# Delta-rule attention on one core: the spread of the state's decays one block step earlier

## The chip, the core and the metric

The kernel runs on one core of one Trainium2 chip. A core has five engines with queues of their own: TensorE (PE in the profile; its weight loads are PEld), VectorE (DVE), ScalarE (ACT), GpSimd (POOL) and SyncE (SP), which issues the DMAs here. They wait for one another by semaphores. The metric is the device time of one execution in microseconds (us).

## The reference, cut to what matters

A sequence of 4096 tokens of width 256 goes through a recurrent attention layer with 8 heads, a residual sum, a layer norm, a mixture of experts and a second norm. The recurrence is what the change touches. For each head it keeps a state of 64 x 128 that decays per value channel and is corrected by the error of a read:

```python
def step(S, ins):
    q_t, k_t, v_t, a_t, b_t = ins
    read = jnp.einsum('bhk,bhkv->bhv', k_t, S)
    err = read - v_t
    S = a_t[:, :, None, :] * S - b_t[:, :, None, None] * k_t[..., None] * err[:, :, None, :]
    o_t = jnp.einsum('bhk,bhkv->bhv', q_t, S)
    return (S, o_t)
```

`a_t` is a sigmoid of a projection of the input, one number for each of 8 x 128 value channels. Before the recurrence q, k and v pass a causal convolution over 4 tokens; after it the outputs are normed, gated and projected.

## The kernel before, in words

The attention part works in 16 tiles of 256 tokens, a tile in 8 **steps** of 32 tokens, a step in 4 **block steps** of 8 tokens (`i` = 0 to 3). So a tile has 32 block steps, which this document calls **slots**, numbered `s` = 0 to 31; slots 0, 4, 8, ... are first block steps, slots 1, 5, 9, ... second ones. All engines run the same list of slots, each in its own queue, in the order in which the code of `body` writes it; nothing is reordered by a scheduler.

The chain that goes from slot to slot is the same each time. DVE solves the 8 tokens of the slot with some nine small instructions that end in the scaled errors `UF` (L894). PE transposes `UF` (`rows`, L625), ACT copies the result to `uT` (L454), PE multiplies it with the cross products of the next block (`block_reads`, L633), and DVE starts to solve the next slot from that (L872). DVE also rescales the rows of `UF` between (L853), which has to wait for the transposes.

Once a step the state is renewed: `update` (L649) on PE in the last block step, `next_state` (L902) on DVE, and `state_reads` (L618) on PE for the step that follows. The decayed old state `SD` (`decayed_state`, L898) is made by DVE in the third block step. For it the decay of the whole step has to stand in the state's own layout, in three moves: `decay_rows` on PE (L604, one transpose of the 8 decay rows from `D0`), `decay_rows` on ACT (L450, their copy to `ddT`), and `decay_bc` on PE (L610, four products with a selector that spread them over PSUM bank 0). `D0` comes from POOL's `prefixes` (L302) and bank 0 is free for it once DVE's `carry` has read it (`xs_in`, L840).

Around this each slot carries a piece of two other tiles. `post_slot` norms, gates and projects the tile before (slots 1 to 20: squares and scaling on ACT at L500 and L501 from PE's L712 and L701, an ACT square root at L509, gates at L515 from PE's L571, PE products L723 and L738). `pre_slot` projects and convolves the tile after (slots 14 to 31: PE projections L571, ACT's last tap L459, DVE's convolution L919, ACT's silu L469, PE's L668, and the decays' sigmoids at L477, in slots 20, 22, 24 and 26). `FILL` and `busy` put products on PE whose result is not used (L639).

In the second block step PE has, in this order, `rows`, one filler, `block_reads`, `decay_bc`, `cross_grams` (L590), the post and pre pieces, and in some slots fillers. ACT waits there for `cross_grams`: its copies of them (L439) are followed by the keys' copies (L403), the tables of the next step (L430 to L432), and its post and pre pieces; the next slot's `uT` copy stands behind all of that.

PE checks for the decay rows (`dd_in`) ahead of the transposes of the second block step:

```python
if i == 0:
    pe.wait_ge(krow_in, n + 1 + CR)
if i == 1:
    pe.wait_ge(dd_in, n + 1 + CR)
```

Of the kernel before, what the change touches and what calls it, by code (L numbers as in the profile page):

```python
# [42 lines left out]
CR = 2  # L43


def attention(nc, io, dram, logits_all):

    ctx = ExitStack()
    with ctx:
# [3 lines left out]
        def sem(name):  # L53
            return ctx.enter_context(nc.semaphore(name))
# [97 lines left out]
        kx_in, qkx_in, gx_in, krow_in, slots_in, tabs_in, dd_in, ut_in = (sem(n) for n in (  # L152
            "kx_in", "qkx_in", "gx_in", "krow_in", "slots_in", "tabs_in", "dd_in", "ut_in"))
        gc_ps, ge_ps, kr_ps, dd_ps, dbc_ps, ut_ps, rh_ps, upd_a_ps, upd_ps, rs_ps = (sem(n) for n in (
            "gc_ps", "ge_ps", "kr_ps", "dd_ps", "dbc_ps", "ut_ps", "rh_ps", "upd_a_ps", "upd_ps", "rs_ps"))
# [25 lines left out]
        def number(st):  # L181
            return st[0] * NS + st[2]

        def tiles(eng, body):
            for t in range(NT):
                body(t, t % 2, t < NT - 1, t > 0)
# [208 lines left out]
        def _(act):  # L395
# [46 lines left out]
            def key_rows(st):  # L442
                n, b = number(st), st[2] % 2
                act.wait_ge(kr_ps, n + 1 + CR)
                act.copy(Krow[:, b], kr_out).then_inc(krow_in, 1)

            def decay_rows(st):
                n = number(st)
                act.wait_ge(dd_ps, n + 1 + CR)
                act.copy(ddT[:, :], dd_out).then_inc(dd_in, 1)  # L450

            def rows(st, i):
# [9 lines left out]
            def silu(u, par, f):  # L462
                act.wait_ge(conv_done, u * 16 + f + 1 + 2)
                if f >= 6:
                    act.wait_ge(beta_used, u * 12 + f - 4 - 1 + 2)
                if 6 <= f < 10:
                    act.wait_ge(key_in, u * PR + f - 5)
                dst = QK[:, par, f, 1, :] if f < PR else sil[:, f % 2, :]
                act.activation(dst, acc[:, f % 2, :], ACT.Silu).then_inc(silu_done, 1)  # L469
# [5 lines left out]
            def forget(u, par, e):  # L475
                act.wait_ge(a_ps, u * H + e // 2 * 2 + 2)
                act.activation(a[:, par, e, :], pc[:, e % 2 * TT:(e % 2 + 1) * TT], ACT.Sigmoid, bias=ba[:, e:e + 1]).then_inc(a_in, 1)  # L477

            def betas(u):
                act.wait_ge(beta_logit, u + 1)  # L480
                act.activation(beta_p[:, :], pc[0:H, TT:2 * TT], ACT.Sigmoid, bias=bb[:, :])
                act.activation(beta[:, :], pc[0:H, TT:2 * TT], ACT.Sigmoid, bias=bb[:, :]).then_inc(beta_sig, 1)

            def pre_slot(u, par, s):
                if s == 17:
                    betas(u)
                if s in (19, 21, 23, 25):
                    forget(u, par, s - 19)
                    forget(u, par, s - 18)
                if 14 <= s < 30:  # L490
                    silu(u, par, s - 14)
                if 19 <= s < 23:
                    key(u, par, s - 15)
                if 13 <= s < 29:
                    last_tap(u, s - 13)
# [27 lines left out]
            def body(tile, par, pre, post):  # L523
                for st, n1, n2, i, s in slots_of(tile, par, pre):
                    rows(st, i)
                    if i == 0:
                        if n1:
                            expand_queries(n1)
                            slots(n1)
                        decay_rows(st)  # L530
                    if i == 1:
                        if n1:
                            cross_grams(n1)
                        if n2:
                            expand_keys(n2)
                        if n1:
                            tables(n1)
                    if i == 2 and n1:
                        key_rows(n1)
                    if post:  # L540
                        post_slot(tile - 1, 1 - par, s - 1)
                    if pre:
                        pre_slot(tile + 1, 1 - par, s - 1)

            act.wait_ge(loaded, 16 * n_loads)
            act.wait_ge(ready_set, 13)
# [11 lines left out]
            tables((0, 0, 0))  # L558
            cross_grams((0, 0, 0))
            key_rows((0, 0, 0))  # L560
            tiles(act, body)
            for s in range(20):
                post_slot(NT - 1, 1, s)

        @block.tensor
        def _(pe):
# [27 lines left out]
            def key_rows(st):  # L594
                n, b = number(st), st[2] % 2
                pe.wait_ge(gx_in, n + 1 + CR)
                for g in range(2):
                    i = tr(kr_out[:, g, :], kx[:, b, 2 * g:2 * g + 2].rearrange("p r g t -> p (r g t)"), ident[:, :])
                i.then_inc(kr_ps, 1)

            def decay_rows(st):
                n, b = number(st), st[2] % 2
                pe.wait_ge(d0_in, n + 1 + CR)
                tr(dd_out, D0[:, b, :, M - 1, CH], ident[:, :]).then_inc(dd_ps, 1)  # L604

            def decay_bc(st):
                n = number(st)
                pe.wait_ge(xs_in, n + 1 + CR)
                for p in range(PR):
                    i = mm(dbc[:, p, :], sel_p[:, p, :], ddT[:, :], start=True, stop=True)  # L610
                i.then_inc(dbc_ps, 1)

            def state_reads(st):
                n, b = number(st), st[2] % 2
                pe.wait_ge(qkx_in, n + 1 + CR)
                pe.wait_ge(st_b, n + CR)
                for p in range(PR):
                    i = mm(bank[0][:, p * P:(p + 1) * P], S[:, p, :], qkx[:, b, p].rearrange("p g x t -> p (g x t)"), start=True, stop=True)  # L618
                i.then_inc(rs_ps, 1)
# [134 lines left out]
            def body(tile, par, pre, post):  # L754
                for st, n1, n2, i, s in slots_of(tile, par, pre):
                    n = number(st)
                    if i == 0:
                        pe.wait_ge(krow_in, n + 1 + CR)
                    if i == 1:
                        pe.wait_ge(dd_in, n + 1 + CR)  # L760
                    if i == 2 and n1:
                        pe.wait_ge(gx_in, n + 2 + CR)
                    if i == 3 and n1:
                        pe.wait_ge(krow_in, n + 2 + CR)
                    rows(st, i)
                    if i < 3:
                        pe.wait_ge(xq_in, n * 3 + i + 3 * CR)
                        if i == 0 and (pre or st[2] < NS - 1):
                            pe.wait_ge(gsm_in, n + 2 + CR)
                        if i == 2 and n2:  # L770
                            block_grams(n2)
                        else:
                            busy(1)
                        block_reads(st, i)
                    else:
                        pe.wait_ge(sd_done, n + 1)
                        mm(upd[:, 0:2, :].rearrange("p a v -> p (a v)"), ident[:, :], wo[:, 0, :], start=True, stop=True)
                        update(st)
                        if n2:
                            pe.wait_ge(gsm_in, n + 3 + CR)  # L780
                            busy(2)
                        if n1:
                            state_reads(n1)
                    if i == 0:
                        decay_rows(st)
                    if i == 1:
                        decay_bc(st)
                        if n1:
                            cross_grams(n1)
                    if i == 2 and n1:  # L790
                        key_rows(n1)
                    if post:
                        post_slot(tile - 1, 1 - par, s - 1, tile + 1)
                    if pre:
                        pre_slot(tile + 1, s - 1, tile - 1 if post else None)
                    if s in FILL and n2:
                        if i < 3:
                            pe.wait_ge(xq_in, n * 3 + i + 1 + 3 * CR)
                        else:
                            pe.wait_ge(gsm_in, n + 3 + CR)  # L800
                        busy(FILL[s])
# [11 lines left out]
            block_grams((0, 0, 1))  # L813
            cross_grams((0, 0, 0))
            key_rows((0, 0, 0))
            state_reads((0, 0, 0))
            tiles(pe, body)
            for s in range(20):
                post_slot(NT - 1, 1, s, NT)
# [752 lines left out]
```

## Time and profile before

| what | number |
|---|---|
| median of 3 runs | 4663.3 us (4653.86 to 4663.92) |
| profiled execution | 4652.21 us, its span 4650.5 us |
| busy, share of the span | PE 86%, DVE 72%, POOL 68%, ACT 40% |
| mean granted TensorE clock | 0.916 of full |
| PE fillers (L639) | 745.5 us busy |
| ACT's wait for the cross products (L439), 500 to 3000 us | 250.0 us in 97 waits |

No engine is busy all the time in the attention part: it is a chain that goes round through DVE, PE and ACT, so what counts is, slot by slot, which of them is late. Such lateness is read from the number in brackets at the end of a row of the timeline: the idle time of the engine before that row, and what ended it.

### The profile page before, as it was taken

To read this page: it belongs to the slowest core of one execution; us is meant where nothing else is said; L and a number is where in the kernel's file an instruction comes from. 1 tells how busy PE (TensorE), PEld (TensorE's weight loads), DVE (VectorE), ACT (ScalarE), POOL (GpSimd) and SP (SyncE) were. 2 spreads that over 40 slices of the span, in tenths; PEclk is the share of its full clock that TensorE was granted. 3 is DMA by queue.
4 is the path that set the end of the run, shared out by engine and by line. 5 is a ranking of instruction groups with operands and counts; after the bars stand their busy time and mean duration, and the time that the engine had idled before them with its cause. 6 is when DMAs were issued, how large, how long until landed. Compare 5 with 4: busy or idle time off the path is not lost. (4 is left out here: it accounts for less than half of the span.)

```text
span 4650.5 us, 65472 instructions
## 1 busy us (share of the span) xinstructions
PE 4020.8 (86%) x20890; PEld 3001.3 (65%) x20890; DVE 3363.6 (72%) x8843; ACT 1881.3 (40%) x4065; POOL 3147.4 (68%) x3640
## 2 busy tenths in 40 slices
PE   4788898888888888888888888888867999999998
PEld 2566565656566565666666565656546888888887
DVE  2577777878777787878777787877745576777767
ACT  3244544535444453535444453544312233333332
POOL 1676766776767677676767677677737667777662
PEclk7699998999989898999989899999868999999999
DMA  4222222232222222322222323232223233333332
GB/s 172 92 80 88 86 83 91 79 98 84 93 85 90 79 95 81 93 87 92 85 89 78 96 78 99 77 100 84 88 83 116 91 122 108 111 120 116 122 94 83
DMA packets 187029, 440.71 MB, mean 95 GB/s; under 512 B 84072, under 2 KB 92648, under 8 KB 176368
## 3 DMA queue, kind: packets, MB, share of 16 engines
q1 hardware_dynamic: 180592, 420.40, 28.0%
q0 software_dynamic: 6144, 16.79, 1.1%
q8 instruction: 137, 2.24, 0.2%
q14 instruction: 156, 1.28, 0.1%
HBM read 394.15 MB, written 42.99 MB: 94 GB/s over the span
## 5 line engine op out<-in xcount | busy, mean ns | idle before, releaser
L639 PE MATMUL bank<-wo,ident 128*128 128x256 f32 x2398 | 745.5, 430 | 33.0 <-DVE XQ L847 32.9
L1442 DVE TENSOR_TENSOR e_hs<-e_g,e_hs 128x512 fp32r<-128x512 f32 x248 | 504.3, 2033 | 170.4 <-ACT e_hs L1326 170.4
L639 PEld LDWEIGHTS bank<-wo,ident 128*128 128x128 f32 x2398 | 468.1, 212 | 141.7 <-DVE XQ L847 50.3
L288 POOL TENSOR_TENSOR R<-R 128x128 f32<-128x128 f32 x128 | 84.1, 657 | 659.8 <-ACT R L423 659.8
L1203 POOL TENSOR_TENSOR e_w<-e_raw,e_one 128x2048 fp32r<-128x2048 f32 x75 | 295.2, 3937 | 254.8 <-PE dn L1283 247.6
L919 DVE SCALAR_TENSOR_TENSOR acc<-bank,taps,acc 128x256 f32<-128x256 f32 x768 | 369.6, 481 | 117.5 <-ACT acc L459 96.5
L454 ACT COPY uT<-bank 128x256 f32<-128x256 f32 x512 | 189.8, 371 | 610.8 <-PE bank L625 610.3
L625 PE MATMUL bank<-ident,UF 128*128 128x128 f32 x1024 | 225.8, 306 | 226.6 <-DVE UF L894 222.4
L1326 ACT CAST e_hs<-e_g 128x512 fp32r<-128x512 f32 x248 | 154.0, 621 | 628.5 <-DVE e_g L1440 628.5
L1264 PE MATMUL up<-e_xs,e_w 128*128 128x512 f32 x992 | 393.8, 397 | 13.4 <-issue 11.7
L633 PE MATMUL bank<-Gx,uT 128*128 128x64 f32 x1536 | 276.1, 307 | 143.5 <-ACT uT L454 136.0
L633 PEld LDWEIGHTS bank<-Gx,uT 128*128 128x128 f32 x1536 | 224.5, 210 | 262.9 <-ACT uT L454 259.3
L1265 PE MATMUL up<-e_xs,e_w 128*128 128x512 f32 x992 | 390.2, 393 | 0.0
L1266 PE MATMUL up<-e_xs,e_w 128*128 128x512 f32 x992 | 389.3, 392 | 0.0
L625 PEld LDWEIGHTS bank<-ident,UF 128*128 128x128 f32 x1024 | 127.7, 155 | 393.8 <-issue 362.9
L1205 POOL TENSOR_TENSOR e_w<-e_raw,e_w 128x2048 fp32r<-128x2048 f32 x75 | 366.8, 4890 | 5.9
L853 DVE TENSOR_TENSOR UF<-UF,bank 128x64 f32<-128x64 f32 (+2 forms) x384 | 109.3, 285 | 287.6 <-PE bank L625 286.9
L334 POOL TENSOR_TENSOR Nq<-Gq,R 128x1024 f32<-128x1024 f32 x128 | 313.9, 2452 | 0.0
L1281 PE MATMUL dn<-e_w,e_hs 128*128 128x256 f32 x992 | 284.0, 286 | 29.5 <-DVE e_hs L1442 28.3
L1440 DVE TENSOR_TENSOR e_g<-e_g,up 128x512 f32<-128x512 f32 x248 | 168.4, 679 | 173.9 <-PE up L1266 172.6
L1283 PE MATMUL dn<-e_w,e_hs 128*128 128x256 f32 x992 | 280.2, 282 | 0.0
L1282 PE MATMUL dn<-e_w,e_hs 128*128 128x256 f32 x992 | 279.6, 282 | 0.0
(221 smaller groups left out, 10792.4 us busy)
## 6 DMA issues: line engine op xcount, KB each, us to landing
Gk<-gram_d SPq DMA_DIRECT2D x128, 1024.0 KB, 6.8
Gq<-gram_d SPq DMA_DIRECT2D x128, 1024.0 KB, 9.0
e_raw<-in_w SPq DMA_DIRECT2D x75, 1024.0 KB, 4.9
e_xr<-xg_d SPq DMA_DIRECT2D x23, 512.0 KB, 5.7
yg_d<-e_ys SPq DMA_DIRECT2D x23, 512.0 KB, 6.5
xg_d<-PN SPq DMA_DIRECT2D x15, 768.0 KB, 10.0
xT<-in_xT SPq DMA_DIRECT2D x17, 256.0 KB, 6.2
xt<-in_x SPq DMA_DIRECT2D x16, 256.0 KB, 6.3
```

Source lines behind the costliest of these rows:

```text
L334: tt(Nq[:, b, :, 16:48].rearrange("p n (t j) -> p n j t", t=4), g[:, :, :, 4:8], R9[:, :, 1:9, 5:9], ALU.mult).then_inc(nq_in, 1)
L625: k = tr(ut_out[:, g, :], UF[:, b, 4 * g:4 * g + 4, :].rearrange("p h t -> p (h t)"), ident[:, :])
L633: k = mm(bank[1][:, 64 * g:64 * g + 64].rearrange("p (y t) -> p y t", t=CH), uT[:, g, :], gx[:, g, :, CH * (i + 1):CH * (i + 2)], start=Tr ...
L639: mm(bank[1][:, 256:512], ident[:, :], wo[:, 0, :], start=True, stop=True)
L919: i = stt(acc[:, f % 2, :], pf[f % 2][:, k:k + TT], taps[:, f, k:k + 1], acc[:, f % 2, :], ALU.mult, ALU.add)
L1203: pool.tensor_tensor(w[:, 0, :], raw[b][:, :], one[:, :].to_broadcast([P, DC * FF]), ALU.mult).then_inc(w_hi, 1)
L1205: pool.tensor_tensor(w[:, 1, :], raw[b][:, :], w[:, 0, :].bitcast(F32), ALU.subtract).then_inc(split, 1)
L1264: pe.matmul(ps[:, :], w[:, 0, cols], xs[b][:, 0, c, :], start=c == 0, stop=False)
L1265: pe.matmul(ps[:, :], w[:, 0, cols], xs[b][:, 1, c, :], start=False, stop=False)
L1266: m = pe.matmul(ps[:, :], w[:, 1, cols], xs[b][:, 0, c, :], start=False, stop=c == DC - 1)
L1281: pe.matmul(o, h_hi, w2[i][:, 0, cols], start=f == 0 and q % 2 == 0, stop=False)
L1442: tt(hs[:, f % 3, 1, :], g[:, f % 2, :], hs[:, f % 3, 0, :].bitcast(F32), ALU.subtract).then_inc(lo_in, 1)
```

## The change

Three things move. PE's transpose of the decay rows goes from the first block step of the step that uses them to the end of the last block step of the step before (behind `state_reads`). ACT's copy of them goes from the first block step, behind the copies to `qkx` and `R`, to the end of its last block step in the step before, behind the post and pre pieces. `decay_bc` goes from the second to the first block step, to the place where the transpose stood. PE's wait for the copy moves with it, from the second to the first block step's transposes, in place of a wait for `krow_in`. ACT's copy also waits until the last spread has been made, since `ddT` is one buffer.

```diff
             def decay_rows(st):
                 n = number(st)
                 act.wait_ge(dd_ps, n + 1 + CR)
+                act.wait_ge(dbc_ps, n + CR)
                 act.copy(ddT[:, :], dd_out).then_inc(dd_in, 1)
...
                             slots(n1)
-                        decay_rows(st)
                     if i == 1:
...
                         pre_slot(tile + 1, 1 - par, s - 1)
+                    if i == 3 and n1:
+                        decay_rows(n1)
...
                     if i == 0:
-                        pe.wait_ge(krow_in, n + 1 + CR)
-                    if i == 1:
                         pe.wait_ge(dd_in, n + 1 + CR)
...
                             state_reads(n1)
+                            decay_rows(n1)
                     if i == 0:
-                        decay_rows(st)
+                        decay_bc(st)
                     if i == 1:
-                        decay_bc(st)
                         if n1:
                             cross_grams(n1)
```

For the first step of all, the transpose and the copy are added ahead of the loop.

PE's queue in slots 11 and 12 of a tile, before: the end of slot 11 (from the state reads) and slot 12 down to its first piece of the tile before.

```order
L618 MATMUL bank<-qkx,S 128x128 x4
L723 MATMUL bank<-rowbuf,sel 128x256
L571 MATMUL bank<-xT,wg 128x256 x2
L738 MATMUL bank<-wo,a 128x256 x2
L625 MATMUL bank<-ident,UF 128x128 x2
L639 MATMUL bank<-wo,ident 128x256
L633 MATMUL bank<-Gx,uT 128x64 x2
L604 MATMUL bank<-ident,D 8x128
L723 MATMUL bank<-rowbuf,sel 128x256
```

The same stretch of PE's queue in the changed kernel, whose line numbers are 3 higher here.

```order
L621 MATMUL bank<-qkx,S 128x128 x4
L607 MATMUL bank<-ident,D 8x128
L726 MATMUL bank<-rowbuf,sel 128x256
L574 MATMUL bank<-xT,wg 128x256 x2
L741 MATMUL bank<-wo,a 128x256 x2
L628 MATMUL bank<-ident,UF 128x128 x2
L642 MATMUL bank<-wo,ident 128x256
L636 MATMUL bank<-Gx,uT 128x64 x2
L613 MATMUL bank<-rowbuf,sel 128x128 x4
L726 MATMUL bank<-rowbuf,sel 128x256
```

The transpose (L604, now L607) has gone up to the state reads, and the four products of the spread (now L613) stand where it stood, so everything in slot 12 behind `block_reads` comes after them.

ACT's queue in slots 11 and 12, before: a gate (L515) ends slot 11, and slot 12 begins with the `uT` copy.

```order
L454 COPY uT<-bank 128x256
L515 ACTIVATE sil<-bank 128x256
L454 COPY uT<-bank 128x256
L414 COPY qkx<-QK 64x4x64 x2
L423 COPY R<-a 128x32x8
L450 COPY rowbuf<-bank 8x128
L515 ACTIVATE sil<-bank 128x256
```

The same in the changed kernel (L451 is the copy of the decay rows, L455 that to `uT`).

```order
L455 COPY uT<-bank 128x256
L516 ACTIVATE sil<-bank 128x256
L451 COPY rowbuf<-bank 8x128
L455 COPY uT<-bank 128x256
L414 COPY qkx<-QK 64x4x64 x2
L423 COPY R<-a 128x32x8
L516 ACTIVATE sil<-bank 128x256
```

The copy of the decay rows now ends slot 11 on ACT, behind the gate and ahead of the `uT` copy of slot 12.

## Rows read from the trace of the kernel before

**Rows 1.** Grouped instructions, 500-3000 us: count, busy us, mean ns, idle before, releaser.

```profile
L610 PE MATMUL bank<-rowbuf,sel 8*128 8x128 f32 x768 | 112.8, 286 | 0.0
L439 ACT COPY Gx<-bank 64x256 f32<-64x256 f32 x194 | 71.2, 367 | 251.2 <-PE bank L590 250.0
L450 ACT COPY rowbuf<-bank 8x128 f32<-8x128 f32 x96 | 24.5, 255 | 2.3
```

**Rows 2.** Timeline, tile 6, DVE L853, slots 5, 10, 22, 26, 30: start, length, [idle].

```profile
1400.36 0.29 DVE L853 TENSOR_TENSOR UF<-UF,bank 128x128 f32<-128x128 f32 x1 [0.59 <-PE bank L625]
...
1432.90 0.35 DVE L853 TENSOR_TENSOR UF<-UF,bank 128x192 f32<-128x192 f32 x1 [1.54 <-PE bank L625]
...
1510.64 0.35 DVE L853 TENSOR_TENSOR UF<-UF,bank 128x192 f32<-128x192 f32 x1 [3.98 <-PE bank L625]
...
1537.05 0.35 DVE L853 TENSOR_TENSOR UF<-UF,bank 128x192 f32<-128x192 f32 x1 [1.57 <-PE bank L625]
...
1564.24 0.35 DVE L853 TENSOR_TENSOR UF<-UF,bank 128x192 f32<-128x192 f32 x1 [3.00 <-PE bank L625]
```

**Rows 3.** Timeline, tile 6, PE in slot 9: the spread, then the cross products.

```profile
1428.36 1.15 PE L610 MATMUL bank<-rowbuf,sel 8*128 8x128 f32 x8
1429.44 0.66 PE L590 MATMUL bank<-qkx,kx 128*64 128x128 f32 x8
```

**Rows 4.** Timeline, tile 6, ACT: the copy to uT of slot 6.

```profile
1409.09 0.37 ACT L454 COPY uT<-bank 128x256 f32<-128x256 f32 x1
```

**Rows 5.** Timeline, tile 6, PE: slot 4, then the transposes of slots 5 and 9.

```profile
1396.82 0.27 PE L604 MATMUL bank<-ident,D 128*8 128x128 f32 x1
1396.93 1.03 PE L712 MATMUL bank<-a,cen 128*128 128x256 f32 x4
...
1399.91 0.41 PE L625 MATMUL bank<-ident,UF 128*128 128x128 f32 x2 [0.37 <-DVE UF L894]
...
1426.90 0.41 PE L625 MATMUL bank<-ident,UF 128*128 128x128 f32 x2 [0.42 <-DVE UF L894]
```

**Rows 6.** Timeline, tile 6, slots 4 and 5, DVE and ACT.

```profile
1395.60 0.41 DVE L840 TENSOR_TENSOR XS<-D,bank 128x256 f32<-128x256 f32 x1
...
1398.58 0.38 ACT L500 ACTIVATE acc<-bank 128x256 f32<-128x256 f32 x1 [0.64 <-PE bank L701]
...
1399.54 0.22 DVE L894 TENSOR_TENSOR UF<-bank,TE 128x64 f32<-128x64 f32 x1
...
1400.36 0.37 ACT L454 COPY uT<-bank 128x256 f32<-128x256 f32 x1 [0.39 <-PE bank L625]
```

**Rows 7.** Timeline, tile 6, POOL's prefixes; ACT's first copies of slots 4, 8, 20.

```profile
1380.47 1.12 POOL L302 TENSOR_TENSOR D<-R,D 128x72 f32<-128x72 f32 x3
...
1395.90 0.37 ACT L454 COPY uT<-bank 128x256 f32<-128x256 f32 x1 [0.50 <-PE bank L625]
...
1422.74 0.37 ACT L454 COPY uT<-bank 128x256 f32<-128x256 f32 x1 [1.27 <-PE bank L625]
...
1495.43 0.37 ACT L454 COPY uT<-bank 128x256 f32<-128x256 f32 x1 [0.82 <-PE bank L625]
```

**Rows 8.** Timeline, tile 6, slots 20 and 21: PE, ACT and DVE.

```profile
1496.46 1.89 PE L571 MATMUL bank<-xT,wa 128*128 128x256 f32 x8
...
1497.49 1.28 ACT L477 ACT_TABLE_LOAD   x1
1498.79 0.84 ACT L477 ACTIVATE a<-bank,ba 128x256 f32<-128x256 f32 x2
...
1502.15 1.52 DVE L919 SCALAR_TENSOR_TENSOR acc<-bank,taps,acc 128x256 f32<-128x256 f32 x3 [0.91 <-ACT acc L459]
```

**Rows 9.** Timeline, tile 6, PE's fillers in slot 0.

```profile
1370.58 3.55 PE L639 MATMUL bank<-wo,ident 128*128 128x256 f32 x8 [0.33 <-DVE XQ L847]
```

**Rows 10.** Timeline, tile 6, PE: a projection in slot 21.

```profile
1506.37 2.10 PE L571 MATMUL bank<-xT,wk 128*128 128x259 f32 x4
```

**Rows 11.** Windows, slot 21: PE, PEld, DVE, ACT, POOL busy; PEclk granted; DMA.

```profile
1505.00:1510.00 5.00, 5.00 (x15) 3.28 (x12) 1.48 (x6) 3.66 (x10) 2.95 (x8) 0.50 0.01 2
```

More of the change, by code:

```diff
@@ L560, in _ @@
             key_rows((0, 0, 0))
+            decay_rows((0, 0, 0))
             tiles(act, body)
@@ L815, in _ @@
             key_rows((0, 0, 0))
+            pe.wait_ge(krow_in, 1 + CR)
+            decay_rows((0, 0, 0))
             state_reads((0, 0, 0))
```

## Prediction

> **What bounds the kernel now.** I read the grouped instructions first. From 500 to 3000 us, inside the attention part, no line stands out by its idle time as a bottleneck, but one wait says where to look: ACT stands idle for 250.0 us in front of its copies of the cross products, x194 in pairs, so 2.6 us in each of 97 steps, until PE's L590 comes [rows 1]. In the code only ACT's copies to `qkx` release L590, a slot earlier, and the spread of the decays (L610) stands straight ahead of it. So in the second block step both PE and ACT have a queue that begins with the spread.
>
> Then the timeline, slot by slot, for one tile. DVE's rescaling L853 waits for PE's transposes. Where PE is in time, as in slot 5, that wait is 0.59 us; this is the round trip and no lateness. At the heads of the third block steps it is longer: 1.54 us in slot 10, 3.98 in slot 22, 1.57 in slot 26, 3.00 in slot 30 [rows 2]. There PE ran late through the slot before, the second block step. In slots 2 and 6 the late one is ACT: its copy to uT in slot 6 starts at 1409.09 with no idle in front [rows 4], so ACT came to it straight out of its own queue (where it is in time, as in slot 5, the copy starts at 1400.36, 0.60 us after UF is done at 1399.76, and ACT idles ahead of it [rows 6]). So every second block step, save those hidden behind DVE's norm work (17) and outside the post pieces, is overfull on PE or ACT. First block steps are not: PE waits 0.37 and 0.42 us for UF at the ends of slots 4 and 8 [rows 5].
>
> **What a spread costs on PE.** L610 starts at 1428.36 and L590 behind it at 1429.44 [rows 3]: 1.08 us of PE's queue, though its own row says 1.15, as products overlap. The transpose L604 starts at 1396.82 and the next product at 1396.93 [rows 5]: 0.11 us, with an overlap of 0.16. So the second block step loses 1.08 us on PE, the first gains 1.08 - 0.11 = 0.97, the last gains 0.11. ACT's copy of the rows, 0.26 us [rows 1], moves from the first to the end of the last.
>
> **What is won, per tile**, in the slot that follows each second block step:
> - Slots 2 and 6, where ACT is late: its chain begins with L590, which comes 1.08 earlier, and runs on without idle to the uT copy [rows 4]. 2 x 1.08 = 2.16. What PE and DVE do next there starts from that copy, so nothing else takes its place.
> - Slot 10: 1.54 - 0.59 = 0.95, all of it since 0.95 is under 1.08; slot 14 is like it. 1.90.
> - Slot 22: 3.98 - 0.59 = 3.39 late, so the full 1.08; 2.3 stay.
> - Slot 26: 1.57 - 0.59 = 0.98, of which some 0.2 is that its transposes themselves run slowly; 0.8.
> - Slot 30: 3.00 - 0.59 = 2.4 late in this tile, where slot 29 ran at half clock; in tiles where it did not, less or nothing. I credit half of 1.08, 0.54; bounds 0 and 1.08.
> - Slot 18: DVE's own work is the bound, nothing.
>
> Sum 6.48 us.
>
> **What is lost, per tile:**
> - Slots 9 and 13, PE: slack 0.42 (its idle [rows 5]) + 0.16 overlap = 0.58 against 0.97 more work: 0.39 each, 0.78.
> - Slot 5: PE alone would be 0.97 - 0.53 = 0.44 late. ACT is worse. In slot 4 it waits 0.64 us for PE's products L712, then squares and scales, and ends 0.39 before 1400.36, at 1399.97, 0.21 after UF [rows 6]. With L712 0.97 later it ends 1.18 after UF, and the copy that starts 0.60 after UF now starts about 1.21 after: 0.61.
> - Slots 21 and 25: the decays' sigmoids. PE's projections for them run 1496.46 + 1.89 = 1498.35, and ACT starts its sigmoids at 1498.79, behind its table load [rows 8]. With the spread ahead the projections end at 1499.32, so the sigmoids start 0.56 later. ACT works without idle to the next uT copy from there, and DVE already waits 0.91 us for ACT's last tap (L919). 2 x 0.56 = 1.12.
> - Slot 4, the new wait at the head of a step. ACT's pieces of slot 3 end 0.50 before its copy at 1395.90 [rows 7], so 0.10 after UF. Its new copy starts behind that and, as PE's transpose comes ahead of L712, 0.11 later, and takes 0.26: done 0.47 after UF, the transposes start 0.05 after that instead of 0.15 after UF. 0.38.
> - Other heads: before slot 8 ACT idles 1.27 us, of which 0.6 lie after UF, so it is done 0.67 before UF; before slot 20, 0.82, so 0.22 before [rows 7]. 0.11 + 0.26 fits for slot 8 and is over by 0.15 for slot 20, which DVE covers with the carry products that it has ahead of L853 there. 0.
> - Slot 1: fillers in slot 0 wait 0.33 us for DVE (L847) and take 3.55 us where the clock is half [rows 9], and PE is late there. Where it is full, they fit with the spread ahead. 0.97 - 0.33 = 0.64 in some tiles, 0 in others; I take 0.3.
> - Slots 17 and 29: nothing. Slot 16 is DVE's, and in slot 28 PE waits for the convolution anyway.
>
> Sum 0.78 + 0.61 + 1.12 + 0.38 + 0.3 = 3.19 us.
>
> Two waits that come with the change cost nothing by the rows. The spread needs bank 0 read by DVE's L840, done at 1396.01 in slot 4, and PE gets to that place at 1396.82 [rows 6, 5]. The early transpose needs POOL's prefixes; they end at 1381.59, 14 us before the step that uses them begins [rows 7]. Behind the transpose in PE's queue would stand the pieces of the last block step, and behind those ACT.
>
> **Sum.** 6.48 - 3.19 = 3.29 us per tile. Fifteen tiles carry a tile before (slots 1 to 20) and fifteen a tile after (14 to 31): 15 x 3.29 = 49 us. Against the profiled execution's 4652.2 that gives 4603; its like for the median of the runs, 4663.3, is 4614. The runs lie between 4653.9 and 4663.9, and I say 4606.
>
> One term depends on how long a switch of ACT's tables takes. The rows show 1.30 us from the start of the load to that of the sigmoids [rows 8]. The Trainium skill, "ScalarE: Activation LUTs", What ACT_TABLE_LOAD costs, counts 2.66 us for every switch, the load and a drain. By that the sigmoids could not start before 1500.15, the later projections would be hidden, the 1.12 would be nothing and the sum 66 us. The trace shows no such drain, so its 1.30 stands.
>
> **Rivals.**
> - *It nets to nothing.* PE is busy end to end in slots 4, 8 and 12 too, up to its 0.4 us; if slack in first block steps is taken in full elsewhere (all losses twice as large, 6.4 us) or if ACT's chain in slots 2 and 6 has another bound right under the first, gains and losses meet: 4652. For: most costs come from places where I only have 0.4 us of cover. Against: 1.08 of lateness is removed at seven places and at most 0.97 added at five that have slack.
> - *The new wait at the head of the step* (slower). PE cannot transpose the first UF of a step until ACT has copied the decay rows, and ACT does so behind silu, key and last tap, which wait for DVE's convolution and PE's projection. If the copy comes 1 us late at seven heads (not slot 0, where ACT is idle), that is 7.0 - 0.38 = 6.6 us per tile against 3.29: 15 x 3.3 = 50 us slower, 4702. It decides from a mean of (3.29 + 0.38) / 8 = 0.46 us per head. For: it stands in the chain, with nothing beside it on PE. Against: 0.67 and 0.22 us of room [rows 7].
> - *Half clock* (slower). In this tile PE ran slot 21 at a granted clock of 0.50, the 1.2 GHz level, busy for all of 5.0 us [rows 11], a projection taking 2.10 us [rows 10]; at 2.4 GHz it would be half, so a stretch like that costs 2.5 us. After the change PE waits 0.56 us longer for ACT ahead of it and has 1.08 us less to do. Two more such stretches in every tile (slots 21, 25, 29) cost 5.0 against 3.29: 26 us slower, 4678. It decides from 1.3. For: PE's idle ahead of these slots grows. Against: idle time shrinks as much in slots 2, 6, 16 and 28. The Trainium skill, "TensorE: Matmul & The Clock Gate", What's actually happening, says that the throttled state is the default and activity releases it; by that rule the same work in less time should on the whole raise the clock, the other way.
> - *More than forecast.* The losses at 21, 25 and 1 hide behind lateness that stays (2.0 less), and slots 2, 16 and 29 keep their clock (1.5 more): 6.8 x 15 = 102 us, 4555 or so.
>
> **How the numbers follow.** Forecast (20 to 85 us won) 0.62, more 0.10, nothing 0.12, head wait 0.08, half clock 0.05, and 0.03 for small gains and losses in between. Within 0.2%, about what a measurement here can tell from no change, means 4654 to 4673. Faster: 0.62 + 0.10 + 0.04 of the cases around nothing = 0.76; same 0.11; slower 0.13. The forecast's own range is 4570 to 4640; to leave out no more than 2 in 10 the range goes from 4562 to 4662.
>
> **What would show it.** Right: in the profile after, ACT's idle ahead of L439's like falls by about 1.1 us a step (250 us to some 145); L853's wait in slots 10 and 14 falls to 0.6; PE's idle ahead of the transposes of slots 5, 9 and 13 is gone; ACT waits for PE ahead of the sigmoids in slots 20 and 24. Wrong: PE idle at the heads of slots 8 to 28 with ACT's copy of the decay rows as releaser; a lower granted clock in the attention part than before; or the uT copies of slots 2 and 6 as late as they were.

## The result and the profile after

| | median of runs | profiled execution | span |
|---|---|---|---|
| before | 4663.3 us (4653.86 to 4663.92) | 4652.21 us | 4650.5 us |
| changed | 4607.28 us (4603.82 to 4623.32) | 4623.32 us | 4621.6 us |

The ratio of the mean times is 0.9895, 95% interval 0.9854 to 0.9936: 49 us of 4663 are gone. The profiled execution of the changed kernel is the slowest of its three. In it the stretch from the first to the last write of `UF` took 3259.9 us, against 3301.5 before: 41.6 us of gain in the attention part, while the rest of the execution took 12.7 us more. Hardly anything was changed there, and that rest differs from run to run: from the last `UF` to the end it took 1227 us before, 1235 in the change and 1228 in copy_first.

The groups of the changed kernel over the same stretch of 2500 us as [rows 1] (columns as there; L613 is the spread, L451 the copy of the decay rows, L478 the decays' sigmoids):

```profile
L613 PE MATMUL bank<-rowbuf,sel 8*128 8x128 f32 x776 | 119.1, 295 | 0.0
L439 ACT COPY Gx<-bank 64x256 f32<-64x256 f32 x194 | 71.0, 366 | 135.6 <-PE bank L593 134.5
L478 ACT ACTIVATE a<-bank,ba 128x256 f32<-128x256 f32 x98 | 41.1, 470 | 33.7 <-PE bank L574 32.3
L451 ACT COPY rowbuf<-bank 8x128 f32<-8x128 f32 x98 | 24.9, 254 | 50.9 <-PE bank L607 48.8
```

ACT's wait for the cross products fell from 250.0 to 134.5 us, 1.2 us a step: that is the spread, out of their way. New are a wait of 32.3 us ahead of the sigmoids and one of 48.8 ahead of the copy of the decay rows. These sums show where ACT waits, not what the change is worth, since ACT is not always the late one; that is read slot by slot.

The rescaling of `UF`, L856 now, in tile 6 of the changed kernel, at the heads of slots 10, 22, 26 and 30 and, last, of slot 9 [rows 2]:

```profile
1422.91 0.35 DVE L856 TENSOR_TENSOR UF<-UF,bank 128x192 f32<-128x192 f32 x1 [0.59 <-PE bank L628]
...
1496.78 0.36 DVE L856 TENSOR_TENSOR UF<-UF,bank 128x192 f32<-128x192 f32 x1 [0.59 <-PE bank L628]
...
1524.32 0.35 DVE L856 TENSOR_TENSOR UF<-UF,bank 128x192 f32<-128x192 f32 x1 [0.59 <-PE bank L628]
...
1548.71 0.36 DVE L856 TENSOR_TENSOR UF<-UF,bank 128x192 f32<-128x192 f32 x1 [0.59 <-PE bank L628]
...
1418.24 0.29 DVE L856 TENSOR_TENSOR UF<-UF,bank 128x128 f32<-128x128 f32 x1 [0.53 <-PE bank L628]
```

In this tile all the lateness at the heads of the third block steps is gone: each waits the plain round trip of 0.59. Slot 9, where I had counted a loss, is not late at all.

The other side, in the timeline of the changed kernel: ACT, PE and DVE at the head of slot 4 (L451 must be done before L628), then DVE and ACT at the head of slot 5 in tile 8, where the clock was full.

```profile
1382.96 0.49 ACT L502 ACTIVATE a<-bank,lnwb 128x256 f32<-128x256 f32 x1
1383.03 0.22 DVE L897 TENSOR_TENSOR UF<-bank,TE 128x64 f32<-128x64 f32 x1
1383.47 0.25 ACT L451 COPY rowbuf<-bank 8x128 f32<-8x128 f32 x1
1383.78 0.44 PE L628 MATMUL bank<-ident,UF 128*128 128x128 f32 x2 [1.38 <-ACT rowbuf L451]
...
1793.40 0.29 DVE L856 TENSOR_TENSOR UF<-UF,bank 128x128 f32<-128x128 f32 x1 [1.20 <-PE bank L628]
1793.43 0.39 ACT L455 COPY uT<-bank 128x256 f32<-128x256 f32 x1
```

`UF` is done at 1383.25, the copy at 1383.72, and PE transposes at 1383.78, 0.53 after `UF` and not 0.15: 0.38 late. In slot 5 DVE waits 1.20, 0.61 more than the round trip, and ACT comes to its copy with no idle ahead of it, 1.24 us after `UF` (done at 1792.19).

Two tiles of the changed kernel, as windows (columns: window, its length, busy time and count of PE, PEld, DVE, ACT and POOL, granted clock, DMA share, GB/s):

```profile
1360.00:1561.40 201.40, 176.59 (x920) 122.92 (x920) 158.97 (x506) 96.16 (x216) 147.03 (x209) 0.94 0.28 90
1762.70:1970.90 208.20, 184.42 (x920) 129.50 (x920) 159.32 (x505) 96.04 (x216) 147.09 (x209) 0.90 0.26 87
```

Both do the same 920 products, and DVE, ACT and POOL are busy equally long. PE is busy 7.8 us longer in the second, at the lower granted clock, and the tile is 6.8 us longer. So the time of a tile has two parts: what the order of work sets, and what PE's time at half clock (0.50, 1.2 GHz) adds. Over tiles 1 to 14 of each profile a straight line through tile time against time at half clock gives 196.3 us + 0.32 x before and 193.4 us + 0.34 x after; the time at half clock is 33 us a tile before and 34 after. So between these two executions the clock changed little on the whole, though it fell in other slots. The order of work gained 2.9 us a tile by these lines, and 2.3 if both are given one slope: 34 to 44 us in 15 tiles. This is an estimate, as no tile had less than 20 us at half clock.

The times of all the runs hold some clock besides. The kernel before ran 41 more times beside the experiments, between 4678 us at a mean granted clock of 0.910 and 4641 us at 0.920, close to a straight line of 34 us for each 0.01. The three runs of the change had 0.916 to 0.921 and took 4611 us in the mean; at that clock the line gives 4646 for the kernel before. By this estimate some 35 of the 49 us are the order of work, and the rest went with the clock.

### The profile page after: what moved, and what is told of

It reads as the page before. It is cut to its first block and busy times, and to the rows that moved or that the text cites. A ratio compares the mean times of both kernels' runs of the same rounds, so it can differ in the third digit from the quotient of the medians.

```text
span 4621.6 us, 65473 instructions
## 1 busy us (share of the span) xinstructions
PE 4027.6 (87%) x20890; PEld 3008.2 (65%) x20890; DVE 3366.0 (73%) x8843; ACT 1882.3 (41%) x4065; POOL 3149.8 (68%) x3640
## 3 DMA queue, kind: packets, MB, share of 16 engines
q14 instruction: 157, 1.29, 0.1%
## 5 line engine op out<-in xcount | busy, mean ns | idle before, releaser
L642 PE MATMUL bank<-wo,ident 128*128 128x256 f32 x2398 | 765.9, 439 | 13.0 <-DVE XQ L850 13.0
L642 PEld LDWEIGHTS bank<-wo,ident 128*128 128x128 f32 x2398 | 479.5, 218 | 125.3 <-DVE XQ L850 30.8
L628 PE MATMUL bank<-ident,UF 128*128 128x128 f32 x1024 | 226.9, 306 | 231.8 <-DVE UF L897 208.6
L455 ACT COPY uT<-bank 128x256 f32<-128x256 f32 x512 | 189.9, 371 | 487.2 <-PE bank L628 484.5
L628 PEld LDWEIGHTS bank<-ident,UF 128*128 128x128 f32 x1024 | 123.6, 153 | 401.5 <-issue 257.3
L636 PEld LDWEIGHTS bank<-Gx,uT 128*128 128x128 f32 x1536 | 214.8, 202 | 233.7 <-ACT uT L455 232.9
L636 PE MATMUL bank<-Gx,uT 128*128 128x64 f32 x1536 | 263.4, 297 | 115.9 <-ACT uT L455 104.2
L856 DVE TENSOR_TENSOR UF<-UF,bank 128x64 f32<-128x64 f32 (+2 forms) x384 | 109.8, 286 | 253.2 <-PE bank L628 252.7
```

What stands on the lines that cost most here:

```text
L628: k = tr(ut_out[:, g, :], UF[:, b, 4 * g:4 * g + 4, :].rearrange("p h t -> p (h t)"), ident[:, :])
L636: k = mm(bank[1][:, 64 * g:64 * g + 64].rearrange("p (y t) -> p y t", t=CH), uT[:, g, :], gx[:, g, :, CH * (i + 1):CH * (i + 2)], start=Tr ...
L642: mm(bank[1][:, 256:512], ident[:, :], wo[:, 0, :], start=True, stop=True)
```

## Experiments

Ratios are to the kernel before, runs on the same chip. The clock is the mean granted one from 500 to 3000 us of each profile; it was 0.92 before and 0.91 for the change.

| kernel | median | ratio, 95% interval | clock |
|---|---|---|---|
| rows_only | 4671.51 us | 1.0026 (1.0010 to 1.0042) | 0.92 |
| spread_last | 4606.18 us | 0.9884 (0.9861 to 0.9907) | 0.94 |
| copy_first | 4560.35 us | 0.9793 (0.9762 to 0.9823) | 0.94 |
| warm | 4564.78 us | 0.9780 (0.9758 to 0.9803) | 0.93 |
| one_less | 4602.88 us | 0.9877 (0.9846 to 0.9908) | 0.93 |
| before_warm | 4638.27 us | 0.9951 (0.9926 to 0.9976) | 0.93 |
| copy_warm | 4537.64 us | 0.9745 (0.9715 to 0.9776) | 0.96 |
| mixed | 4515.85 us | 0.9672 (0.9639 to 0.9706) | 0.95 |
| before_twice | 4938.15 us | 1.0584 (1.0564 to 1.0604) | 0.86 |
| after_twice | 4759.34 us | 1.0207 (1.0181 to 1.0233) | 0.91 |

**Rows only** (rows_only): the spread back in the second block step.

```diff
-                    if i == 0:
-                        decay_bc(st)
                     if i == 1:
+                        decay_bc(st)
```

> Only the decay rows are early (transpose at the end of the last block step, copy at the end of ACT's, wait ahead of the first transposes); the spread is back in the second block step. Theory (the gain is the spread's 1.08 us taken out of the second block step): the gains of slots 2, 6, 10, 14, 22, 26 and 30 are gone, so L853 idles some 1.5 us again in slots 10 and 14; what is left is the head wait of slot 4, +0.4 us, and 0.1 us less PE work in first block steps: within 10 us of the kernel before, about 4660. Rival (the gain comes from the rows' transpose and copy having left the first block step, on PE and ACT): as fast as the change, about 4607.

4671.51 us, some 10 us over the kernel before on the same chip. DVE at the head of slot 10 waits 1.48 us again (the group of L439 waits 242.1 us):

```profile
1443.17 0.35 DVE L855 TENSOR_TENSOR UF<-UF,bank 128x192 f32<-128x192 f32 x1 [1.48 <-PE bank L628]
```

The early rows alone are a small loss. So the gain hangs on the spread's place.

**The spread twice** (before_twice, after_twice): the four products made two times, in the old and in the new place.

```diff
-                for p in range(PR):
+                for p in (0, 1, 2, 3, 0, 1, 2, 3):
```

> The kernel before with the spread's four products made twice, in the second block step: the opposite of the change's gain. Theory (a spread there is 1.08 us on the chain wherever PE or ACT is late behind it): slots 2, 6, 10, 14 longer by 1.08 us each, 22, 26 and 30 too; slot 18 stays. Some 6.5 us a tile at full clock, 100 us, 4760, more or less by what half clock adds. Rival (PE has room there, the gain of the change was the clock's): under 4690.

> The change with the spread's four products made twice, in the first block step. Theory (there the first spread runs beside the product that spreads the norms in slots 8 and 12, and the rest fits in PE's room; the second has nothing left to hide it): slots 9 and 13 late by 0.7 to 1.0 us (0 in the change), slot 5 by 1.7, slots 21 and 25 by one more us of ACT: 5 us a tile, 75 us over the change, 4680. Rival (first block steps have room for more): under 4630.

A second spread in the old place costs 274 us (4938.15 against 4664.24), far over the 100 expected. With two in the new place the kernel takes 4759.34 us, 95 over the kernel before and, by the ratios, some 146 over the change, where 75 were expected. Where the clock was full, slot 10 of before_twice took 6.98 us instead of 6.07, and slot 13 of after_twice 5.42 instead of 4.59. The excess in the old place goes with the clock: 61 us of a tile at half clock instead of 33 (in after_twice 41 instead of 34). DVE at the heads of slots 13 and 14, in tile 6 of before_twice:

```profile
1564.96 0.29 DVE L853 TENSOR_TENSOR UF<-UF,bank 128x128 f32<-128x128 f32 x1 [0.59 <-PE bank L625]
1572.60 0.35 DVE L853 TENSOR_TENSOR UF<-UF,bank 128x192 f32<-128x192 f32 x1 [3.64 <-PE bank L625]
```

Slot 14 waits 3.05 us over the round trip, in part at half clock (1.86 in tiles where the clock was full), where slot 10, its like, waited 0.95 [rows 2]. So a spread is cheaper in first block steps, but not free: where there is room it is for one, and the second shows, at full clock, in slots 1, 13, 21 and 25, with 0.8 to 0.9 us each.

**The spread last** (spread_last): behind the pieces of the other tiles in the first block step.

```diff
-                    if i == 0:
-                        decay_bc(st)
                     if i == 1:
...
+                    if i == 0:
+                        decay_bc(st)
                     if s in FILL and n2:
```

> The change, but the spread stands at the end of the first block step, behind the pieces of the other tiles instead of ahead of them. Theory (the change loses in slot 5 because ACT's squares come 0.97 us later, and in slots 21 and 25 because the decays' sigmoids do): these losses go, ACT's copy to uT in slot 5 is in time again and starts in slots 21 and 25 as early as before or earlier; PE's 0.4 us in slots 5, 9 and 13 stays. 1.7 us a tile less in the granted full clock, so 25 us under the change, about 4582. Rival (PE is full in these slots, the place within the slot does not matter): same as the change, 4607 within 10.

The total did not move (4606.18 us), though the theory held where it spoke. In slots 20 and 21, tile 6, the sigmoids follow their load at once, as before, and slots 21 and 25 take 6.0 and 5.8 us, against 7.07 and 6.76 in the change at full clock:

```profile
1476.12 1.28 ACT L478 ACT_TABLE_LOAD   x1
1477.41 0.84 ACT L478 ACTIVATE a<-bank,ba 128x256 f32<-128x256 f32 x2
```

But slots 9 and 13 are late now, which they were not in the change. PE at the end of slot 8 and the head of slot 9, then DVE there:

```profile
1404.31 1.15 PE L613 MATMUL bank<-rowbuf,sel 8*128 8x128 f32 x8
1405.39 0.44 PE L628 MATMUL bank<-ident,UF 128*128 128x128 f32 x2
...
1405.87 0.29 DVE L856 TENSOR_TENSOR UF<-UF,bank 128x128 f32<-128x128 f32 x1 [1.11 <-PE bank L628]
```

Here the spread runs alone for its whole 1.08 us, and the transposes start 0.63 us after `UF` (done at 1404.76). In the change the same spread runs beside another product; PE at that place (slot 8, tile 6):

```profile
1414.70 0.82 PE L613 MATMUL bank<-rowbuf,sel 8*128 8x128 f32 x5
1415.26 0.48 PE L726 MATMUL bank<-rowbuf,sel 8*128 8x256 f32 x1
1415.36 0.38 PE L613 MATMUL bank<-rowbuf,sel 8*128 8x128 f32 x2
1415.58 0.37 PE L726 MATMUL bank<-rowbuf,sel 8*128 8x256 f32 x1
1415.58 0.27 PE L613 MATMUL bank<-rowbuf,sel 8*128 8x128 f32 x1
1415.88 1.13 PE L574 MATMUL bank<-xT,wg 128*128 128x256 f32 x4
```

L726 starts while L613 has three of its eight rows in the trace to go, and the projection behind them starts 1.18 us after the spread did, 0.10 later than behind a spread alone. The norms' product by itself takes 0.62 us there (rows_only, where no spread stands ahead of it):

```profile
1434.08 0.69 PE L726 MATMUL bank<-rowbuf,sel 8*128 8x256 f32 x2
1434.70 1.13 PE L574 MATMUL bank<-xT,wg 128*128 128x256 f32 x4
```

One after the other the two would take 1.08 + 0.62 = 1.70 us, and side by side they take 1.18. At full clock slots 5, 21 and 25 are together 2.2 us shorter than in the change, and slots 9, 11 and 13 2.1 longer (5.43, 7.69 and 5.42 against 4.60, 7.28 and 4.59): what the one order saved the other lost.

**The copy first** (copy_first): in slots 3, 7 and 11 ACT copies the decay rows ahead of its pieces of the tile before.

```diff
+                    if i == 3 and n1 and s < 15:
+                        decay_rows(n1)
                     if post:
                         post_slot(tile - 1, 1 - par, s - 1)
                     if pre:
                         pre_slot(tile + 1, 1 - par, s - 1)
-                    if i == 3 and n1:
+                    if i == 3 and n1 and s >= 15:
                         decay_rows(n1)
```

> The change, but in the last block steps of slots 3, 7 and 11 ACT copies the decay rows ahead of the pieces of the tile before, where ACT is idle. Theory (the head wait costs only in slot 4, 0.4 us): slot 4's transposes are in time, all else stays: 6 us under the change, 4601. Rival (the head wait is nothing but a shift of work that waits anyway): no difference. Either way the lateness of the transposes of slot 4, 0.38 us in the change, must go to nothing.

ACT and PE at the head of slot 4, tile 6: the copy is made in ACT's idle time, and PE transposes 0.15 after `UF`.

```profile
1360.71 0.25 ACT L451 COPY rowbuf<-bank 8x128 f32<-8x128 f32 x1 [3.67 <-PE bank L609]
...
1363.13 0.22 DVE L899 TENSOR_TENSOR UF<-bank,TE 128x64 f32<-128x64 f32 x1
1363.50 0.41 PE L630 MATMUL bank<-ident,UF 128*128 128x128 f32 x2 [1.00 <-DVE UF L899]
```

The term is 0.41 us a tile as expected (slot 4: 4.87 to 4.46 us, all other slots alike to about 0.1 at full clock), 6 us in all. The total fell by some 47 against the change, far more than the 6 expected. The rest goes with the clock: 23 us of a tile at half clock instead of 34. The same tile 6 as a window:

```profile
1338.70:1536.70 198.00, 173.65 (x920) 122.38 (x920) 158.78 (x506) 95.82 (x216) 147.33 (x209) 0.96 0.29 92
```

Why a shift of 0.4 us in slot 4 takes PE out of half clock elsewhere was not shown.

**More products on PE where it waits for ACT** (warm, before_warm, copy_warm), and **one fewer where it waits for DVE** (one_less: the entry of slot 15 taken out of `FILL`).

```diff
+WARM = {2: 2, 6: 5}
...
                             block_grams(n2)
+                            if post and s in WARM:
+                                busy(WARM[s])
```

> The change with 2 more unused products on PE in slot 2 and 5 more in slot 6, where PE waits for ACT (from the second tile on). Theory (what is left of the spread between tiles, 201 to 209 us each in the change, is time at half clock, one third of a us lost for each us at half clock, and PE's idle stretch in slot 6 is followed by half clock in slots 6 to 8): half clock in slots 6 to 8 goes, slot 7, 1.8 us longer than before in the change, loses that; 2 to 3 us a tile, 4570 to 4580. Rival (fillers only delay the copy to uT's followers): the transposes and block reads of slot 6 come later, 4607 or more.

> The kernel before with the 2 and 5 unused products more in slots 2 and 6. Theory (they take away half clock in slots 6 to 8 whatever the place of the spread): slot 7 falls from 9.1 to 7.3 us, 30 to 45 us under the kernel before, 4615 to 4630; the change's own part is then what lies between this and the change with the same products (4565). Rival (they help only with the spread moved, since without it PE is late anyway): within 10 us of before.

> The change with ACT's early copy of the decay rows in slots 3, 7 and 11 and the products in slots 2 and 6. Theory by the order of work: slot 4 loses its 0.4 us and slots 6 to 8 their half clock: 4540 to 4560. What half clock does in the other slots, in the theory, is not to be said ahead: 20 us to either side. Rival (both gains are one and the same, the clock's): 4560, as each alone.

> The change with one filler fewer on PE in slot 15, where PE waits for UF afterwards. Nothing on the chain moves at full clock. Theory (a tile's time is a part that the order of work sets, 193.4 us in the change, and a third of its time at half clock, and small shifts of when PE works move the second): slot 15 and 16 keep their 7.31 and 6.84 us, but the half clock's time in a tile, 34 us in the change, becomes another, and the whole moves by more than 10 us either way. Rival (the times follow the order of work alone): 4607 within 10.

With the products slot 7 takes 7.6 us (warm), 7.9 (before_warm) and 7.3 (copy_warm), against 9.1 before and 10.85 in the change; 7.28 is what it takes at full clock. The stretch of slots 5 to 8 of tile 6 in the change and in warm, as windows with granted clocks of 0.86 and 0.96:

```profile
1392.30:1418.00 25.70, 21.31 (x108) 14.58 (x107) 18.70 (x57) 10.40 (x23) 14.49 (x23) 0.86 0.28 83
```

```profile
1370.50:1395.00 24.50, 21.78 (x116) 14.97 (x116) 18.83 (x57) 11.15 (x26) 18.28 (x27) 0.96 0.30 85
```

So unused products in PE's idle time bought back the clock in these slots and cost nothing there. Without the move they give 0.5% and with it 1.2% (0.9895 to 0.9780). For the kernel before that is 25 us where I expected 30 to 45, as half clock came back in other slots (slots 10 and 14 took 7.3 and 7.0 us there, against 6.07). With the copy first the products gave 0.9745, where each alone gave 0.9793 and 0.9780: the two gains do not add up in full, nor are they one and the same. One product fewer kept slots 15 and 16 at 7.31 and 6.84 us and changed the half clock from 34 to 29 us a tile, but the total lay within 10 us of the change: on that my theory's number failed and the rival's held.

**Mixed**: copy_warm, with the spread last in slots 4, 20 and 24 alone.

```diff
+LAST = (4, 20, 24)
...
-                    if i == 0:
+                    if i == 0 and s not in LAST:
                         decay_bc(st)
...
+                    if s in LAST:
+                        decay_bc(st)
                     if s in FILL and n2:
```

> As the last one, and the spread stands at the end of the first block step in slots 4, 20 and 24 alone, ahead of the other tiles' pieces in the rest. Theory (slots 21 and 25 lose by the late sigmoids, slot 5 by the late squares, and slots 9 and 13 lose only where the spread comes last): slot 21 about 6.0 us (7.07 in the change), slot 25 about 5.8 (6.8 at full clock), slot 5 under 5.1, slots 9 and 13 at 4.6: 2 us a tile under the last one, 30 us. Rival (half clock gives it back, as with the spread last in all): no faster than the last one.

4515.85 us, ratio 0.9672: the fastest, 3.3% under the kernel before and 2.2% under the change. Slots 21, 25 and 5 take 6.02, 5.83 and 4.93 us as expected. Slots 9 and 13 take 4.6 at full clock only, and 5.8 and 6.1 in the mean, since half clock now falls there. 22 us came of the 30.

## Why the prediction was right, and where its terms were not

- *What bounds it:* right. ACT and PE began their second block step behind the spread, and with it gone ACT's wait for the cross products fell by 1.2 us a step, forecast 1.1 (135 us left, 145 forecast).
- *Gains in slots 2, 6, 10 and 14:* right at full clock. Slots 10 and 14 took 5.05 us instead of 6.07 (1.02, forecast 0.95). Slot 2 took 5.57 in the change and 6.65 in rows_only, slot 6 7.64 in warm and 8.72 in before_warm; in rows_only and before_warm the spread stands in the old place.
- *Gains in slots 22, 26 and 30, 1.08, 0.8 and 0.54:* too large as work. I had read them in a tile where the clock was half there. DVE in the kernel before where it was full, in slot 26 of tile 13 and in slot 30 of tile 9, and in slot 22 of tile 6 of rows_only:

```profile
2986.46 0.35 DVE L853 TENSOR_TENSOR UF<-UF,bank 128x192 f32<-128x192 f32 x1 [0.59 <-PE bank L625]
...
2186.52 0.35 DVE L853 TENSOR_TENSOR UF<-UF,bank 128x192 f32<-128x192 f32 x1 [0.59 <-PE bank L625]
```

```profile
1519.17 0.35 DVE L855 TENSOR_TENSOR UF<-UF,bank 128x192 f32<-128x192 f32 x1 [0.92 <-PE bank L628]
```

  Slots 26 and 30 were not late there at all, and slot 22, for which the kernel before has no tile at full clock, by 0.33. At full clock slots 26 and 30 fell from 6.15 and 6.10 us to 5.97 both, and slot 22 from 6.46 (rows_only) to 5.97: 0.8 in all, where 2.42 was forecast. In the mean over the tiles they fell by 2.2, 0.9 and 1.3, as half clock went from them to others: slots 5, 7 and 29 are 1.5, 1.8 and 0.6 us longer in the mean (0.66 of that in slot 5 is the loss counted there). Slot 22 was to keep 2.3 us of lateness and kept none in tile 6. The projection ahead of it takes 1.14 us there and not 2.10 [rows 10].
- *Slots 9 and 13, 0.39 each:* wrong, 0. The term was the spread's 0.97 against 0.58 of room, as if PE did one product after the other. The spread (8 rows at partition 32) and the norms' product behind it (8 rows at partition 0) ran at the same time, so that the projection behind them started 1.18 us after the first of the two, where transpose and norms' product took 0.83 before (1423.66 to 1424.49 in the rows below, slot 8 of tile 6): 0.35 more and not 0.97. spread_last takes that neighbour away, and its transposes there start 0.63 after `UF` and not 0.15: 0.48 of lateness. PE in the kernel before:

```profile
1423.66 0.27 PE L604 MATMUL bank<-ident,D 128*8 128x128 f32 x1
1423.86 0.69 PE L723 MATMUL bank<-rowbuf,sel 8*128 8x256 f32 x2
1424.49 1.13 PE L571 MATMUL bank<-xT,wg 128*128 128x256 f32 x4
```

- *Slots 21 and 25, 0.56 each:* too small, 0.77 (7.07 us against 6.30 before, and 6.76 against 5.99). PE at the sigmoids' projections and ACT in slot 20 of the change, against [rows 8]:

```profile
1485.97 1.28 ACT L478 ACT_TABLE_LOAD   x1
1486.29 2.00 PE L574 MATMUL bank<-xT,wa 128*128 128x256 f32 x8
1488.32 0.84 ACT L478 ACTIVATE a<-bank,ba 128x256 f32<-128x256 f32 x2 [1.07 <-PE bank L574]
```

  ACT waits 1.07 us for the projections; 0.28 of that is the copy no longer ahead of its load, the rest, 0.77 us, comes later than before. The transposed rows had cost PE nothing there (their product ran beside the projections), so the spread came with its full 1.08, and the projections took 2.00 instead of 1.89. PE's transposes at the head of slot 21 are late too, by 0.5, but no more rests on that: spread_last has the same, and its slot 21 takes 6.0.
- *Slots 4 and 5, 0.38 and 0.61:* right. The transposes of slot 4 are 0.38 late, and the slot is 0.41 longer. In slot 5 ACT's copy starts 1.24 us after `UF` instead of 0.60, and the slot is 0.66 longer at full clock. PE's transposes there start 0.79 after `UF`, 0.64 late where I had 0.44.
- *Slot 1, 0.3:* nothing at full clock, but 1.0 in the mean, since its time at half clock went from 0.7 to 2.5 us.
- *The table load:* 1.29 us from its start to the sigmoids in spread_last, as in the trace of before. The 2.66 us that the Trainium skill counts for a switch ("ScalarE: Activation LUTs", What ACT_TABLE_LOAD costs) would have hidden the later projections; no run here shows them.
- *The sum:* 3.29 us a tile forecast; 2.3 to 2.9 by the lines through the tiles. The mechanism was right, but that the total of 49 us was met is in part luck. Three errors of size met: slots 22, 26 and 30 gave 1.6 less at full clock than forecast, slots 9 and 13 did not lose their 0.78, and slots 21 and 25 lost 0.42 more. Slot 27, which no term covered, gave 0.35 (8.01 to 7.66). What the order of work then gave, 34 to 44 us, and what went with the clock make up the 49. The forecast had no term for the clock but in a rival, and in copy_first the clock moved the total by nearly as much as this whole change.
- *Rivals:* the new head wait is real but costs in slot 4 alone (copy_first). Half clock hardly rose or fell on the whole in the change: 34 us of a tile instead of 33, and a granted clock of 0.91 from 500 to 3000 us instead of 0.92, between the two profiled executions. Work does not come for nothing out of a full first block step (after_twice), and the gain stands only because most first block steps had room for one spread. Gains and losses did not meet: at full clock the losses in slots 4, 5, 21 and 25 came to 2.6 us a tile and not 6.4. More than forecast did not come either, as nothing hid the losses of slots 21 and 25.

## What to carry to other kernels

In a chain that goes round several engines, price a moved instruction by what stands behind it in the same queue up to the point where another engine takes over, in the slot that it leaves and in the one that it enters; here that gave the way and the size of the change, with errors of size that met. Look at which neighbours it gets on TensorE: here a small product ran beside another, and the two took 0.5 us less than one after the other. And read every slot twice, at full and at half clock, before lateness, or a difference of one per cent, is put down to the order of the work: most of the lateness of slots 22, 26 and 30 was the clock's.

## What the runs showed that I had not expected

- Two products with 8 rows each, at partitions 32 and 0, ran interleaved on PE: 0.10 us more for both than for the longer one alone (the rows of slot 8 above).
- Tiles of one kernel come in a few lengths, in the change, tiles 0 to 14, 201.3 to 201.6 us four times and 208.2 three times; the three of 208.2 have nearly the same slots at half clock, the four short ones two patterns of them.
- 0.4 us less in one slot of 32 went with 11 us less half clock a tile and 47 us less in all (copy_first), a second spread of 1.08 us in each of the eight steps of a tile with 28 us more half clock and 274 us (before_twice).
